# Turning the tokens through a diagonal of their inverse lengths, in a gated Flamingo and soft-MoE kernel

## The edit

The inverse length of tile t is put on a diagonal of 128 by 128, and u is turned by a product with this diagonal, where it had been a transpose with the identity; `uT_hi` and `uT_lo` then hold u divided by its length. The logits need no product with the inverse lengths: `exp` reads their bank in PSUM, and what had waited for the scaled logits waits for `exp`. `project` gives values divided by the length as well, so both copies out of its bank (`split_y` on ScalarE, `low_y` on VectorE) multiply by the length, made on GpSimd as the clamped sum of squares times the inverse length. In the lists of calls `squares(t)`, `inverse_length(t)` and `diagonal(t)` stand earlier. The spreading of the lengths is gone.

```diff
@@ low_y
-            eng.tensor_tensor(y_part(t, g, 1), by_block(project_bank(t, g)[:, :]), y_part(t, g, 0).bitcast(F32), ALU.subtract).then_inc(y_lo_done, 1)
+            eng.scalar_tensor_tensor(y_part(t, g, 1), by_block(project_bank(t, g)[:, :]), length[:, t:t + 1], y_part(t, g, 0).bitcast(F32),
+                                     ALU.mult, ALU.subtract).then_inc(y_lo_done, 1)
@@ inverse_length (GpSimd)
                 nc.gpsimd.tensor_tensor(inv_length[:, t:t + 1], s, mhalf[:, 0:1], ALU.pow).then_inc(inverse_done, 1)
+                pool.wait_ge(inverse_done, t + 1)
+                nc.gpsimd.tensor_tensor(length[:, t:t + 1], s, inv_length[:, t:t + 1], ALU.mult).then_inc(length_done, 1)
@@ order on GpSimd
             low_w1(pool, nc.gpsimd, 0, 1)
             low_w1(pool, nc.gpsimd, 0, 3)
+            inverse_length(0)
             low_w1(pool, nc.gpsimd, 1, 1)
...
             root(1, 1, var_done, rstd_done)
             low_w1(pool, nc.gpsimd, 2, 2)
+            inverse_length(1)
             low_w1(pool, nc.gpsimd, 2, 0)
...
             root(1, 2, var_done, rstd_done)
             take_magic(pool, nc.gpsimd, 7)
+            inverse_length(2)
             sum_squares(0)
-            inverse_length(0)
             low_mu(pool, nc.gpsimd, 0, 0)
             root(1, 3, var_done, rstd_done)
-            inverse_length(1)
-            inverse_length(2)
             inverse_length(3)
@@ split_y, exp (ScalarE)
-                nc.scalar.activation(y_part(t, g, 0), by_block(project_bank(t, g)[:, :]), ACT.Copy).then_inc(y_hi_done, 1)
+                act.wait_ge(length_done, t + 1)
+                nc.scalar.activation(y_part(t, g, 0), by_block(project_bank(t, g)[:, :]), ACT.Copy, scale=length[:, t:t + 1]).then_inc(y_hi_done, 1)
...
-                act.wait_ge(l_scaled_done, i + 1)
+                act.wait_ge(l_done, i + 1)
...
-                nc.scalar.activation(eT[:, i % 2, :], l_scaled[:, i % 2, :], ACT.Exp, bias=shift[:, :], scale=logit_scale[:, i:i + 1],
+                nc.scalar.activation(eT[:, i % 2, :], logit_bank(i)[:, :], ACT.Exp, bias=shift[:, :], scale=logit_scale[:, i:i + 1],
@@ order on ScalarE
             keep("x", 1)
+            squares(0)
             high_w1(0, 3)
...
             split_y(0, 0)
+            squares(1)
             split_y(0, 1)
...
             square_mu(0, 2)
+            squares(2)
             split_y(1, 0)
...
-            keep_lengths()
             split_y(3, 0)
@@ VectorE
-            def diagonal():
-                dve.wait_ge(inverse_done, NT)
-                nc.vector.tensor_tensor(inv_bc[:, :, :], ident[...], inv_length[...], ALU.mult).then_inc(diagonal_done, 1)
-            def scale_logits(i):
-                ...
-                nc.vector.tensor_tensor(by_block(l_scaled[:, i % 2, :]), by_block(logit_bank(i)[:, :]), inv_bc[:, :, :], ALU.mult).then_inc(l_scaled_done, 1)
+            def diagonal(t):
+                dve.wait_ge(inverse_done, t + 1)
+                if t == 0:
+                    dve.wait_ge(consts_done, 2)
+                if t >= 2:
+                    dve.wait_ge(turned, nth_turn("u", t - 2) + 1)
+                nc.vector.tensor_scalar(length_diag[:, t % 2, :], ident[:, :], inv_length[:, t:t + 1], None, ALU.mult).then_inc(diagonal_done, 1)
@@ order on VectorE
             add_magic(dve, nc.vector, 6)
+            diagonal(0)
             gate(1, 0)
...
             x_scale(3)
+            diagonal(1)
             low_y(dve, nc.vector, 0, 0)
...
             low_y(dve, nc.vector, 0, 2)
+            diagonal(2)
             logit_shift()
...
             low_y(dve, nc.vector, 2, 0)
+            diagonal(3)
             low_y(dve, nc.vector, 2, 1)
-            diagonal()
...
-                scale_logits(i)
@@ turn_in (TensorE)
-                    pe.wait_ge(affine_done, t + 1)
+                    pe.wait_ge(diagonal_done, t + 1)
...
-                    ins = nc.tensor.transpose(TURN_BANKS[k % 2][:, cols], row(NT + t)[:, cols], ident[:, :])
+                    if what == "u":
+                        ins = nc.tensor.matmul(TURN_BANKS[k % 2][:, cols], row(NT + t)[:, cols], length_diag[:, t % 2, :], start=kb == 0, stop=kb == KD - 1, skip_group_check=True)
+                    else:
+                        ins = nc.tensor.transpose(TURN_BANKS[k % 2][:, cols], row(NT + t)[:, cols], ident[:, :])
@@ logits, combine (TensorE)
-                    pe.wait_ge(l_scaled_done, i - 1 if i <= 4 else i)
+                    pe.wait_ge(exp_done, i - 1 if i <= 4 else i)
...
-                    pe.wait_ge(l_scaled_done, E)
+                    pe.wait_ge(exp_done, E)
@@ order on TensorE
             mu_norms(0)
-            spread_lengths()
             project(3, 0)
```

More of the change, by code:

```diff
@@ L84, in flamingo_half @@
         sumsq = sb("sumsq", [P, NT])
-        inv_length = sb("inv_length", [P, NT])
+        inv_length, length = sb("inv_length", [P, NT]), sb("length", [P, NT])
         mu_sumsq = sb("mu_sumsq", [P, E])
@@ L109, in flamingo_half @@
         b1_bc = sb("b1_bc", [P, 2, W])
-        inv_bc = sb("inv_bc", [P, NT, P])
+        length_diag = sb("length_diag", [P, 2, P])
         with ExitStack() as first:
@@ L131, in flamingo_half @@
         b2_raw, b2_hi, b2_lo = sb("b2_raw", [E, D]), sb("b2_hi", [E, D], F32R), sb("b2_lo", [E, D], F32R)
-        l_scaled = sb("l_scaled", [P, 2, N])
         eT_hi = wts_hi[:, ET_PLACE, :].rearrange("p (s n) -> p s n", n=OWN)
@@ L177, in flamingo_half @@
         centred, affine_done, squares_done, inverse_done = sem("centred"), sem("affine_done"), sem("squares_done"), sem("inverse_done")
-        diagonal_done, inv_spread, inv_done = sem("diagonal_done"), sem("inv_spread"), sem("inv_done")
+        length_done, diagonal_done = sem("length_done"), sem("diagonal_done")
         w1_hi_done, w1_lo_done = [[sem(f"{n}{g}") for g in range(NG)] for n in ("w1_hi_done", "w1_lo_done")]
@@ L183, in flamingo_half @@
         mu_scale_done, mu_hi_done, mu_lo_done = sem("mu_scale_done"), sem("mu_hi_done"), sem("mu_lo_done")
-        l_done, l_scaled_done = sem("l_done"), sem("l_scaled_done")
+        l_done = sem("l_done")
         exp_done, eT_hi_done, eT_lo_done = sem("exp_done"), sem("eT_hi_done"), sem("eT_lo_done")
@@ L544, in tanh_gains @@
                 nc.scalar.activation(tgf[:, :], gf[:, :], ACT.Tanh).then_inc(tanh_done, 1)
-            def keep_lengths():
-                act.wait_ge(inv_spread, 1)
-                nc.scalar.activation(inv_bc[:, :, :], by_block(TURN_BANKS[0][:, :]), ACT.Copy).then_inc(inv_done, 1)
             def sum_x(t):
@@ L657, in _ @@
             high_w1(1, 3)
-            squares(0)
             keep("x", 2)
@@ L672, in _ @@
             keep("x", 3)
-            squares(1)
             split_y(1, 1)
-            squares(2)
             high_mu(0, 3)
@@ L772, in logit_shift @@
                 nc.vector.tensor_scalar(shift[:, :], shift[:, :], 0.0, -1.0, ALU.max, ALU.mult).then_inc(shift_done, 1)
-            def diagonal():
-                dve.wait_ge(inverse_done, NT)
-                nc.vector.tensor_tensor(inv_bc[:, :, :], ident[:, :].rearrange("p (a c) -> p a c", a=1).to_broadcast([P, NT, P]),
-                                        inv_length[:, :].rearrange("p (t a) -> p t a", a=1).to_broadcast([P, NT, P]), ALU.mult).then_inc(diagonal_done, 1)
-            def scale_logits(i):
[L782 to L786, removed]
-                nc.vector.tensor_tensor(by_block(l_scaled[:, i % 2, :]), by_block(logit_bank(i)[:, :]), inv_bc[:, :, :], ALU.mult).then_inc(l_scaled_done, 1)
+            def diagonal(t):
[5 more added lines that the diff above has]
+                nc.vector.tensor_scalar(length_diag[:, t % 2, :], ident[:, :], inv_length[:, t:t + 1], None, ALU.mult).then_inc(diagonal_done, 1)
             def attention_scale(t):
@@ L1082, in warm_up @@
                     nc.tensor.matmul(bank["acc0"][:, :], wT_hi[:, 0, 0:P], wT_hi[:, 0, :], start=True, stop=True)
[L1084 to L1088, removed]
             def mu_norms(g):
```

## The computation

```python
x = x + tanh(g_xattn) * quant_dequant(layernorm(x)) @ quant_dequant(ctx).T     # blocks of 128, fp8 grid
u = layernorm(layernorm(x)) * gamma + beta
x_n   = u / max(|u|, 1e-12) * scale              # |u|: length of a token's row
mu_n  = mu / |mu|                                # over the 512 features
logits   = einsum('nd,des->nes', x_n, mu_n)
dispatch = softmax(logits, over tokens n)
combine  = softmax(logits, over all slots e*s)
slot_in  = einsum('nd,nes->esd', u, dispatch)    # the undivided u
h   = gelu(slot_in @ W1 + b1)
out = einsum('esd,nes->nd', h @ W2 + b2, combine)
x = x + tanh(g_ffn) * out
```

## Baseline

| | before |
|---|---|
| time, median of 3 runs (lowest to highest) | 245.72 us (245.41 to 247.72) |
| span of the profiled execution, slowest core | 244.5 us |
| spans of the eight cores | 239.6 to 244.5 us |
| TensorE busy | 175.4 us (72%), 854 instructions |
| VectorE busy | 150.7 us (62%), 294 instructions |
| ScalarE busy | 102.0 us (42%), 218 instructions |
| GpSimd busy | 116.4 us (48%), 126 instructions |
| share of the chain that ended last | PE 33%, DVE 27%, issue 21%, ACT 8%, POOL 6% |

### Profiler output for the unedited kernel

One profiled execution on the slowest core, in us unless ns is written; L12 is line 12 of the kernel. 1 busy time (PEld: TensorE's weight loads), 2 busy tenths in 40 slices (PEclk: granted clock), 3 DMA queues, 4 the chain that ended last, 5 costly groups with the idle time before them and its releaser, 6 DMA issues.

```text
span 244.5 us, 2684 instructions; the slowest of 8 cores (239.6 to 244.5 us)
## 1 busy us (share of the span) xinstructions
PE 175.4 (72%) x854; PEld 143.1 (59%) x854; DVE 150.7 (62%) x294; ACT 102.0 (42%) x218; POOL 116.4 (48%) x126
## 2 busy tenths in 40 slices
PE   0000000068288988998999999998999989999993
PEld 0000000046065766886888878777888868888772
DVE  2050000899997998678147989675471866668622
ACT  2060001446806523723119386852149532566320
POOL 1010200969837947757005757693308843332670
PEclk9999999999659999998898999999999999999999
DMA  7989400000000000200360240183011021111222
GB/s 161 285 300 356 100 0 0 0 0 3 1 0 0 0 3 9 77 0 8 143 200 0 42 177 0 50 204 93 0 44 46 0 86 43 47 43 43 61 70 86
DMA packets 6237, 16.98 MB, mean 69 GB/s; under 512 B 1088, under 2 KB 1088, under 8 KB 5200
## 3 DMA queue, kind: packets, MB, share of 16 engines
q1 hardware_dynamic: 6224, 16.81, 23.0%
HBM read 16.29 MB, written 0.52 MB: 69 GB/s over the span
## 4 chain that ended last, share of the span: by engine, by line
PE 33%; DVE 27%; issue 21%; ACT 8%; POOL 6%; DMA 3%; POOLq 1%; ACTq 0%; DVEq 0%
PE bank_logits L1027 12%; PE bank_acc L1027 7%; DVE wT_lo L763 4%; DVE wts_lo L300 3%; PE bank_turn L1027 2%; DVE rows L306 2%; PE bank_acc L1082 2%; PE bank_slots L1140 2%; ACT mu_squares L578 2%; PE bank_turn L1125 2%; ACT wts_hi L565 2%; DVE wts_hi L838 2%; DMA w_raw<-w 1%; DVE rows L821 1%; DMA rows<-ctx_w 1%
## 5 line engine op out<-in xcount | busy, mean ns | idle before, releaser
L1082 PE MATMUL bank_acc<-wT_hi 128*128 128x512 f32 x28 | 12.5, 626 | 51.2 <-ACT wT_hi L538 51.2
L1082 PEld LDWEIGHTS bank_acc<-wT_hi 128*128 128x128 f32 x28 | 9.0, 329 | 53.5 <-issue 51.2
L432 POOL TENSOR_SCALAR w_hi<-w_raw 128x512 fp32r<-128x512 f32 x16 | 10.6, 665 | 37.1 <-PE bank_acc L1027 36.3
L1027 PE MATMUL bank_logits<-uT_hi,wts_hi 128*128 128x512 f32 x56 | 22.8, 406 | 1.7 <-DVE wts_lo L300 1.3
L522 ACT ACTIVATE rows<-rows,quant 128x128 f32<-128x128 f32 x24 | 7.6, 389 | 36.7 <-DVE quant L739 30.8
L1027 PE MATMUL bank_logits<-uT_hi,wts_lo 128*128 128x512 f32 x56 | 22.2, 396 | 0.0
L1027 PE MATMUL bank_logits<-uT_lo,wts_hi 128*128 128x512 f32 x56 | 22.1, 395 | 0.0
L434 POOL TENSOR_TENSOR w_lo<-w_raw,w_hi 128x512 fp32r<-128x512 f32 x16 | 21.1, 1317 | 1.3
L294 POOL TENSOR_TENSOR wts_lo<-wts_raw,wts_hi 128x512 fp32r<-128x512 f32 x15 | 20.2, 1360 | 1.8 <-ACT wts_hi L565 1.8
L418 POOL TENSOR_TENSOR mu_squares<-mu_squares 128x1024 f32<-128x1024 f32 x4 | 9.6, 2398 | 20.7 <-ACT mu_squares L578 20.7
L608 ACT ACTIVATE e_hi<-bank_turn 128x512 fp32r<-128x512 f32 x16 | 9.5, 593 | 22.6 <-PE bank_turn L1125 22.5
(11 more groups left out here) (188 smaller groups left out, 525.7 us busy)
## 6 DMA issues: line engine op xcount, KB each, us to landing
wts_raw<-w SPq DMA_DIRECT2D x4, 1024.0 KB, 11.0
wts_raw<-mu SPq DMA_DIRECT2D x4, 1024.0 KB, 7.6
w_raw<-w SPq DMA_DIRECT2D x16, 256.0 KB, 2.7
rows<-ctx_w SPq DMA_DIRECT2D x4, 256.0 KB, 4.5
b_bc<-b SPq DMA_DIRECT2D x4, 256.0 KB, 11.3
x_own<-x SPq DMA_DIRECT2D x2, 256.0 KB, 6.3
x_rest<-x SPq DMA_DIRECT2D x2, 256.0 KB, 6.3
out<-x_own SPq DMA_DIRECT2D x2, 256.0 KB, 2.1
```

What stands on the lines that cost most here:

```text
L432: nc.gpsimd.tensor_scalar(w2_hi[:, e % W2_SLOTS, :], w2_raw[:, e % 2, :], 1.0, 1.0, ALU.mult, ALU.mult).then_inc(w2_hi_done, 1)
L1027: ins = nc.tensor.matmul(dst, a, c, start=start and n == 0, stop=stop and n == len(passes) - 1, skip_group_check=not check)
L1082: nc.tensor.matmul(bank["acc0"][:, :], wT_hi[:, 0, 0:P], wT_hi[:, 0, :], start=True, stop=True)
```

## Measured

The edit cost 4.5% of the run time.

The changed kernel took 257.33 us (median of 4 runs, 255.61 to 260.63), the kernel before 246.08 us in the same comparison. The ratio is 1.045, with a 95% interval from 1.039 to 1.051: slower by about 11 us.

What follows compares the result with a forecast made beforehand. It took a serial VectorE-to-TensorE chain up to about 124 us, then a full TensorE, as the bounds. 3 + 1 + 2 + 0.5 - 1.5 + 0.5 = 5.5 us gave 251.2 us, range 247.5 to 254.5.

Steps and rivals of the forecast that it cites:

- +6.5 us for the first stage: Up to about 124 us, tiles passing one after another from VectorE to TensorE: the added waits 3 + 1 + 2, turns 0.5.
- -1 us for what was removed: Logits' products and spreading of the lengths removed: 1.5 us gained, 0.5 us taken back for the held logits bank.
- Tile 0: 3 us later: Gate after tile 0's affine, behind squares, inverse length and diagonal: from 75.68 us to near 78.7, 3 us on the chain.
- Tiles 1 and 2: 1 and 2 us: Their turns of u: about 2 us latency from affine to diagonal, partly behind other VectorE work, costing 1 us and 2 us.
- The turn as a full product: 0.5 us once or twice: Turn of u on TensorE: 1.1 us where it cost 0.66, adding 0.5 us once or twice on the chain.
- Tile 3: 0: Last tile's turn: no cost, as the old chain also had inverse, diagonal and 1.12 us of spreading.
- The second stage: 1.5 us gained, 0.5 us given back: TensorE full, 126 to 222 us, idle only 3.4: removal gains 1.5 us, bank held until the exponential costs 0.5.
- The strongest way to the other side: Stalls before turns fall into TensorE gaps, spreading saves 1.1 us, logits' stage returns 3.4: near 241 us; over 1% faster 0.06.
- the held bank: Second stage: logits bank held until the exponential, which stands behind the copy of the turned exponentials; 0.5 us taken back.

## Afterwards

### Why the prediction was wrong

The prediction gave 251.2 us (247.5 to 254.5) and slower with a chance of 0.84. The direction was right. The size was not: +5.5 us were forecast and about +11 measured, above the range.

**Main cause, stated outright.** The change makes every turn of u (the second norm's result, brought into the layout for the products, once for each of the four tiles of 128 rows) wait for a chain over three engines: squares on ScalarE, clamp and power on GpSimd, the diagonal on VectorE. TensorE stands idle for 6.9 us in front of the four turns, where the kernel before had 1.8 us and 1.1 us more in front of the spreading (core 4), and a lower clock follows. With that wait taken away, and the product kept, the stretch from the first product to the first logits fell from 71.6 to 64.8 us, of a loss of 9.1 us there. The second cause is `exp` reading the logits' bank itself, 2.9 us of loss when it was done alone in the kernel before. The forecast had +6.5 us for the first stage, where 9.1 came, and -1 us for what was removed, in the second stage above all, where 3.1 came: the second stage is the larger part of the miss.

**Tile 0: 3 us later.** Nearly right. The steps came as forecast (squares behind the copy of x, one low part of W1, clamp and power, diagonal), and VectorE stood idle for 3.04 us. Counted from the end of affine (the second norm's last step), the gate behind the diagonal came 2.4 us later than before. The stretch up to the first `project` grew by 3.7 us, 0.6 of it the longer turn and about 0.5 the low clock (with TensorE's gaps filled it took 21.0 us in place of 21.5).

**Tiles 1 and 2: 1 and 2 us.** The waits themselves were about right: on core 4 the gaps in front of these two turns grew from 1.10 and 0.74 us to 1.57 and 2.59 us. But from the first `project` to the last turn the kernel lost 6.9 us, against 3 us and a share of the 0.5 us for the turns. A term that was left out is TensorE's clock. On a core where a turn came behind a gap of 2.59 us, that turn took 2.05 us in place of 1.16, and the granted clock was 0.57 for the next 4 us (1.00 is 2.4 GHz, 0.5 is 1.2 GHz). With matmuls put into the gaps of the four turns, and every wait kept, this stretch fell from 39.2 to 36.7 us and the whole first stage by 3.0 us. The longer turns are 1.1 us of the rest, and the new gap in front of the last turn 0.5.

**The turn as a full product: 0.5 us once or twice.** The price of one was right (1.16 us for 8 matmuls where a transpose took 0.60 to 0.66 for 4), the number on the chain was not. With the transpose put back and the wait for the diagonal kept, 2.5 us came back, no less than four times the 0.50 to 0.56 us between the two. Each turn stands behind a wait for its diagonal, and nothing hid it. As a full product a block of 128 by 128 shows 2 matmul records and as a transpose 1. The Trainium skill ("FP8 and Floating Point Precision", section "TensorE Precision Notes") says that a true float32 product takes four passes through the array; no run here counts the passes, only that the time nearly doubles.

**Tile 3: 0.** The change gained a little there: the spreading of the inverse lengths, 1.12 us behind a gap of 1.13 us, is gone. The stretch from the last turn to the first logits was 11.7 us on four cores and 13.3 us on the four others, where the clock was low behind the spreading; it fell to 10.9 us on all eight.

**The second stage: 1.5 us gained, 0.5 us given back.** Wrong in sign, and this is the step that failed outright. The stage lost 3.1 us. The freed VectorE work wasn't on the path: TensorE had waited 0.4 us at most for a scaled logits tile. What the product had done, besides scaling, was to free the bank without regard to ScalarE: on core 4 it ended 0.6 to 2.9 us behind the last matmul of the logits, where `exp` in the changed kernel ended 0.6 to 5.9 us behind it. The prediction named the held bank and the copy in front of `exp`, and priced it at 0.5 us for the stage. The trace has three waits of 0.6 to 0.7 us and one of 2.7 us, behind a GELU that waited for its input and a table load of 1.28 us. A low clock went with the long wait on seven of the eight cores: the core that kept its full clock took 117.8 us for the stage, those with 3.4 us at the lower one 119.4 to 119.5. So here too the clock was a term left out. With the copy by VectorE put back, the stage took 117.1 us in place of 119.5, although VectorE did its 16 operations again.

**The strongest way to the other side**, stalls falling into gaps of TensorE and the stage giving back its 3.4 us of idle time, didn't come: the stalls made new gaps, and TensorE waited longer in the stage than before.

The pieces found by the single runs overlap and don't add up: without the diagonal both the gap and its low clock go, and what is then left on the chain is another wait (2.0 us for GpSimd's low part of W1), which the change made by moving the inverse length of tile 1 ahead of it. What the change would cost with GpSimd's order put right wasn't tried.

### What to carry to other kernels

A copy out of PSUM that looks like pure overhead may be what decouples two engines. Before it is dropped, look in the trace at the longest thing that can stand in front of the new reader in its own order, here a GELU and a table load, not at its mean delay. Moving a small factor from late, parallel work to the input of the chain makes its whole latency serial in every tile: count operations and engines crossed, once per tile. A new gap of TensorE may cost more than its length: price it with and without slower matmuls behind it, by a low-clock stretch of the same trace, and compare cores that had the stretch with cores that hadn't.

### What the runs showed that was not expected

Filling gaps with 31 useless matmuls made the first stage 3.0 us shorter.

The length of one gap didn't tell whether the clock would fall. In the changed kernel the turn behind a gap of 2.12 us on core 3 took 1.85 us in place of 1.16. A low clock also followed a gap of 1.12 us (the spreading, core 5 of the kernel before, granted clock 0.57 over the next 4 us) and one of 1.58 us (the transpose put back and the wait for the diagonal kept, core 4, 0.50 from 92.0 to 95.4 us). It did not follow a gap of 1.57 us (changed kernel, core 4), two turns behind 2.10 us that took 1.09 us together (again the kernel with the transpose and the wait), one of 2.54 us (the transpose without the diagonal, core 2), or the 2.71 us in front of the logits on core 3 of the changed kernel. What decides it isn't shown here.

Taking some 2 us of work off TensorE (four transposes for four full products) gave nothing on seven of eight cores where no diagonal was waited for: another engine's fixed order ended last, and the clock was low for 6.8 us there. And near the beginning of the second stage the kernel before was granted a clock of 0.81 for 9.5 to 15.2 us, while the changed kernel was granted 1.00; why isn't shown.
